# Attention and feed-forward on one core: the product with W_O moved behind the projection in TensorE's even slots

## What was changed

In a slot with an even number TensorE's `project_out` is called behind the slot's `project_v` or `project_qk` instead of in front of it. Nothing else differs.

```diff
@@ -473,8 +473,6 @@
                     transposes(s - 1, it)
                 if not (last and s + 2 >= SLOTS):
                     scores(s + 2, it)
-                if s % 2 == 0 and s >= 4 and not (last and s - 4 >= SLOTS):
-                    project_out((s - 4) // 2, it)
                 if s % 2 and s >= 3 and not (last and s - 3 >= SLOTS):
                     weigh_values((s - 3) // 2, it)
                 pj, vp = pj_at(s, last), vp_at(s, last)
@@ -488,6 +486,8 @@
                     if c == 0 and head % 2 == 0:
                         pe.wait_ge(ws_lo, it * ITER_WS + W_CHUNKS * (head // 2 + 1) - 1 + WS_RING)
                     project_qk(it * ITER_PJ + n, head // 2 % 2, head % 2, c)
+                if s % 2 == 0 and s >= 4 and not (last and s - 4 >= SLOTS):
+                    project_out((s - 4) // 2, it)
```

## The computation

```python
x = x + attn(layernorm(x)); x = x + ffn(layernorm(x))
q, k, v = [einsum('bpd,hde->bphe', x, W) + b for W, b in ...]   # 16 heads
q, k = rotary(q), rotary(k)
scores = where(causal, einsum('bqhd,bkhd->bhqk', q, k) / sqrt(128), 0)
sgn = sign(scores); max_v = max(abs(scores))
attn_w = sgn * exp(sgn * scores - max_v)
attn = attn_w / (sum(abs(attn_w)) + 1e-6)
z = einsum('bkhd,bhqk->bqhd', v, attn)
out = einsum('bqhd,hdm->bqm', z, W_O) + b_O
```

## Baseline

| what | before |
|---|---|
| time, median of 3 runs | 2447.68 us (2446.85 to 2448.57) |
| profiled execution, its own time | 2447.13 us |
| its span | 2445.0 us |
| TensorE matmul busy | 2213.8 us (91%) |
| TensorE weight load busy | 1966.1 us (80%) |
| VectorE busy | 2092.7 us (86%) |
| ScalarE busy | 1720.3 us (70%) |
| GpSimd busy | 1667.0 us (68%) |
| mean granted TensorE clock | 0.975 |

### Its profile

How to read it: one execution, slowest core, us unless ns; L and a number is a source line. 1 busy time by engine, 2 the same in 40 slices (tenths; PEclk the granted TensorE clock), 3 DMA queues, 4 the chain that set the end, 5 groups by cost and what they waited for, 6 DMA issues and landing times.

```text
span 2445.0 us, 50352 instructions
## 1 busy us (share of the span) xinstructions
PE 2213.8 (91%) x14352; PEld 1966.1 (80%) x14352; DVE 2092.7 (86%) x5192; ACT 1720.3 (70%) x3651; POOL 1667.0 (68%) x1592
## 2 busy tenths in 40 slices
PE   5999999988899999997979999999798999999978
PEld 4888888877688888887868888888687888888867
DVE  6999999985799999998579999999857999999984
ACT  3777877783577777787347777777735777777763
POOL 3777877771577777786257777777526777777742
PEclk8999999999899999999989999999898999999999
DMA  4121222221212212122021112212202221122221
GB/s 122 52 54 49 53 56 55 51 66 44 58 51 56 55 51 55 48 54 78 27 69 50 49 51 55 55 51 55 70 27 68 55 56 49 50 51 55 55 65 35
DMA packets 83770, 134.77 MB, mean 55 GB/s; under 512 B 11936, under 2 KB 29984, under 8 KB 83488
## 3 DMA queue, kind: packets, MB, share of 16 engines
q1 hardware_dynamic: 83488, 131.29, 20.0%
HBM read 59.94 MB, written 4.19 MB: 26 GB/s over the span
## 4 chain that ended last, share of the span: by engine, by line
PE 36%; issue 28%; DVE 16%; POOL 10%; ACT 8%; DMA 1%; DVEq 1%; POOLq 0%; ACTq 0%; SPq 0%
PE zp L382 14%; PE mb L382 12%; PE sc L382 5%; PE tp L441 4%; DVE e_sb L803 4%; POOL e_sb L1038 3%; POOL v_sb L1081 3%; DVE raw L768 2%; POOL sg L1020 2%; ACT sg L599 2%; ACT sg L610 2%; DVE wt L722 2%; POOL swp L1026 1%; ACT e_sb L605 1%; DVE den L814 1%
## 5 line engine op out<-in xcount | busy, mean ns | idle before, releaser
L1038 POOL TENSOR_TENSOR e_sb<-e_sb,sg 128x128 f32<-128x128 f32 (+7 forms) x512 | 703.9, 1375 | 219.2 <-ACT e_sb L605 217.1
L382 PE MATMUL sc<-qk 128*128 128x512 f32 (+2 forms) x2304 | 556.5, 368 | 17.0 <-DVE neg_max L809 9.9
L382 PE MATMUL zp<-wt,v_sb 128*128 128x256 f32 x3840 | 515.1, 287 | 19.1 <-DVE acc L829 17.0
L382 PEld LDWEIGHTS zp<-wt,v_sb 128*128 128x128 f32 x3840 | 494.9, 195 | 38.5 <-issue 24.4
L605 ACT ACTIVATE e_sb<-e_sb,neg_max 128x128 f32<-128x128 f32 (+7 forms) x512 | 396.8, 775 | 103.4 <-DVE neg_max L809 103.2
L722 DVE TENSOR_TENSOR wt<-tp,wt 128x512 fp32r<-128x512 f32 (+3 forms) x768 | 400.7, 549 | 61.2 <-ACT wt L582 56.0
L382 PEld LDWEIGHTS sc<-qk 128*128 128x128 f32 x2304 | 378.6, 191 | 71.2 <-issue 13.6
L803 DVE CUSTOM_DVE_ANT_0 e_sb<-sc,sg 128x128 f32<-128x128 f32 (+7 forms) x512 | 383.9, 750 | 47.7 <-POOL sg L1020 41.5
L582 ACT ACTIVATE wt<-tp 128x512 fp32r<-128x512 f32 (+3 forms) x768 | 346.9, 487 | 92.9 <-PE tp L441 85.7
L599 ACT ACTIVATE sg<-sc 128x128 bf16<-128x128 f32 (+7 forms) x512 | 334.0, 652 | 101.9 <-PE sc L382 101.5
L382 PE MATMUL mb<-xt,wqkv 128*128 128x512 f32 x1440 | 384.7, 403 | 19.2 <-DVE raw L768 14.9
(11 more groups left out here) (75 smaller groups left out, 2943.9 us busy)
## 6 DMA issues: line engine op xcount, KB each, us to landing
swp<-raw SPq DMA_DIRECT2D x512, 128.0 KB, 2.3
w_stage<-w_attn SPq DMA_DIRECT2D x136, 256.0 KB, 3.1
e_sb<-x SPq DMA_DIRECT2D x5, 1024.0 KB, 5.3
bias_sb<-biases SPq DMA_DIRECT2D x34, 130.0 KB, 2.5
acc<-x SPq DMA_DIRECT2D x4, 1024.0 KB, 5.5
out<-acc SPq DMA_DIRECT2D x8, 512.0 KB, 3.5
swp<-w_gu SPq DMA_DIRECT2D x8, 352.0 KB, 3.3
raw<-w_gu SPq DMA_DIRECT2D x8, 352.0 KB, 4.9
```

Of the source, the lines that this page charges most:

```text
L382: last = nc.tensor.matmul(dst, stat[a], mov[c], start=start and n == 0, stop=stop and n == 2, skip_group_check=not check)
L1038: nc.gpsimd.tensor_tensor(e, e, sg_tile(tile), ALU.mult).then_inc(w_ready, 1)
```

## A guess before measuring

TensorE and VectorE were taken to bound the kernel by turns. Slot 6's 40 us, 12 us behind slot 0 and about 5 us of VectorE stalls, less about 7 us from slot 4, gave +50 us: 2498 us, range 2462 to 2525 us.

## Timing with the edit

Change in run time: +8.8%.

The changed kernel takes 2664.32 us (2658.21 to 2665.99) against 2447.26 us: a ratio of 1.0883, 95% interval 1.0864 to 1.0903, or 217 us more. The forecast was 2498 us, with a range up to 2525 us.

The account below looks back on a forecast made before the run.

Parts of the forecast that it names:

- The direction: Whole kernel: slower by over 0.2%, chance 0.85; within 0.2%, chance 0.05; faster by over 0.2%, chance 0.10.
- The stalls of VectorE: VectorE waits about 1.2 us for `accumulate`, mostly where TensorE bounds; about 5 us lost ahead of slots 4 and 6.
- The wait of slot 4: Slot 4's projection no longer waits 0.65 us for zt; little is kept, a gain of about 7 us.
- The product in slot 6: TensorE leaves slot 6 one product with W_O later: 0.72 us in each of 56 heads, 40 us.
- slot 6's two waits: TensorE waits in slot 6 for zt (0.81 us), then bank mb (0.34 us); over the run 79.3 and 33.4 us.
- The accumulation behind slot 0: Behind slot 0 the next value product waits for the accumulation: about 0.2 us more in 60 heads, 12 us.

## Afterwards

### Why the prediction was wrong

The direction was right, the size was not: 217 us slower, where 50 us were forecast and at most 77.

**The main cause.** The engine that decides when TensorE may go on in slot 6 is VectorE. With the product with W_O behind the projection, VectorE, which adds that product to the output rows first thing in the next odd slot (`accumulate`), stands until it is there (295 us in all, 11 us before) and reaches slot 6 later. There, in every second head, its addition of a constant to the softmax denominators (den, 128x2) falls under a long GpSimd multiplication and takes 1.84 us. TensorE's gap ahead of the projection of V went from 1.15 to 4.13 us, and behind such a gap its clock is at half. With the addition to den moved behind the work that frees the bank, the changed kernel took 2551 instead of 2664 us; with the gap filled by matmuls that nobody reads it took 2615 us. These two overlap, since a shorter gap also keeps the clock up (mean 0.970 against 0.949), so they don't add. The 2551 us are still 101 us above the kernel before.

**The stalls of VectorE.** The forecast put about 5 us for VectorE's stalls ahead of slots 4 and 6, because most of a stall would fall into stretches that TensorE bounds. This is the step that failed. Each stall was seen (about 1.2 us was forecast behind slot 6; it is 1.5 us in half of the heads and up to 3.3 us in the others, where the product itself runs at half clock). But VectorE has almost no slack to make it up: in the kernel before it was 86% busy over the whole run, and within the heads its idle time in a slot was at most about 0.8 us on average, and at most 0.22 us in slots 5 to 7. The forecast itself calls VectorE nearly without idle time up to slot 6, and then prices its stalls as if it had some. The new order in slots 0, 2 and 4, with slot 6 as before, costs 129 us. In slot 2 alone, a slot in which TensorE waited for next to nothing, it still costs 27 us: slot 4 is 1.18 us longer, and slots 5 and 6 give 0.61 us of it back.

**The wait of slot 4.** The forecast expected little of this saved wait to be kept, and put 7 us of gain for it. It was no gain at all: the new order in slot 4 alone makes the kernel 72 us slower (2522 against 2450 us). The wait of 0.6 us does go, but the product ends later, `accumulate` begins 0.53 us later, den is caught by the longer GpSimd operation, and the gap in slot 6 becomes about 3 us with half the clock behind it. The forecast named slots 0, 2 and 6 as those that delay `accumulate`, and left out slot 4.

**The product in slot 6.** The forecast let TensorE leave slot 6 one product later, 0.72 us in 56 heads, 40 us. The right mechanism, mis-sized: the new order in slot 6 alone costs 75 us (2527 us). The wait before the bank did take in the product's place: it is 2.1 us in every second head, where the old order had two waits of 1.15 us together with the product between them. But VectorE's stall at the next `accumulate` (123 us in all in that kernel) and the clock (mean 0.964 against 0.975) came on top; how the other 35 us divide between them isn't shown. The forecast also read its rows too widely: it took slot 6's two waits for the whole of 79.3 and 33.4 us. By slots, 37.9 us of the first belong to slot 4 and 14.9 us of the second to slot 5, and the wait of 0.81 us is in 28 of the 56 heads only. It gave one price to both kinds of head, whose slot 6 went from about 5.1 to 9.2 us in the one and from 3.8 to 4.5 us in the other.

**The accumulation behind slot 0.** The forecast had about 0.2 us more, 12 us. From the start of slot 1's scores to the start of its value product it is now 1.25 us instead of 0.78, in the changed kernel and in that with slots 0, 2 and 4 alone: 0.47 us, some 28 us in 60 heads. The rows show 0.30 us of it as a wait. The rest is an overlap in the records that a wait takes away: before, the value product started 0.17 us ahead of the recorded end of the scores. No run has slot 0 alone, but 129 us for slots 0, 2 and 4 less 72 and 27 us for 4 and 2 leave about 30 us for it, if they add. Slot 0 itself is also 0.29 us longer in the changed kernel, but in neither of the two kernels with a part of the new order; what they do together there wasn't followed up.

**Half clock.** The forecast had no term for it. The clock's deficit went from 61 to 135 us, and 49 us of time came back when the gap was filled. In the changed kernel the clock was at half behind all 32 gaps of about 4 us and behind none of 24 gaps of 1 us. The Trainium skill, "TensorE: Matmul & The Clock Gate", section "What's actually happening", says that "the default state is throttled, and activity releases the throttle". By that rule an idle TensorE loses its full clock, and the trace agrees.

**The hold of den.** The forecast had no term for this either. That the place of this addition costs 113 us in the changed kernel is measured. That GpSimd is what holds it, the records of all the additions show: in the kernel before and in the changed one, 257 of 257 that began under a GpSimd operation ended 0.02 to 0.03 us behind it, and none of the other 255 took over 0.25 us. The Trainium skill, "SBUF — State Buffer", section "SBUF: two separate sides", says that VectorE's two-port operations and GpSimd share a pair of ports under an exclusive lock, held for the whole instruction. The trace agrees in the times: 0.15 us of work took 1.84 us. That this addition is such a two-port operation no run here shows.

### What to carry to other kernels

When a product is moved later on one engine, follow its consumer: if that engine takes its instructions in order and is nearly full, its stall is carried to the next point where the first engine waits for it, however far off, and "TensorE bounds this stretch" doesn't absorb it. A wait that the move saves on one side isn't a gain until the chain behind it has been followed on the other engine too. Look for cliffs on the way: a tiny VectorE operation that can come to lie beside a long GpSimd one, and a TensorE gap that is long enough for the clock to fall behind it. With the new order in slot 4 alone, the first of them made a delay of 0.53 us into one of 1.23 us. And a stretch that comes in two kinds wants two prices: here most of slot 6's growth was in every second head.

### What the runs showed of the hardware

How often the clock fell behind TensorE's longest gap in slot 6 goes with the length of the gap. Counted over the kernel before, the changed one and the eight variants, with the clock taken as low where its mean over the 7 us behind the gap was under 0.9: about 1 us, none of 162 gaps. About 2 us: 13 of 36 with the chunk of weights split in slot 7, and 16 of 28 with the new order in slot 6 alone. About 2.4 us: 19 of 28 with the addition to den moved later. About 3 us: 27 of 28 with the new order in slot 4 alone, and 28 of 28 with it in slots 0, 2 and 4. About 4 us: all 28 with `accumulate` behind `maxima`, and all 32 in the changed kernel, four of which stand at the end of a sequence and were there before. So there is no single length: the same gap of 2.1 us is followed by either level.

An addition of 128x2 on VectorE lasts 0.15 us, or up to 1.85 us in the same kernel, by what GpSimd is doing. It shows as busy time, not as a wait, so that VectorE's 1.25 us in the kernel before looked like work. Not every small operation is held so: the reciprocal of the same two columns (L819) took at most 0.163 us in either kernel, though 69 of them in the changed one began with over 0.4 us of a GpSimd operation still to come.
